# Sums of products in bursts of four groups, six product slots and a 4096-byte DMA scratch, in a bilinear recommender tower

### Which function is being tuned?

```python
e = jnp.stack([tbl_f[ids[:, f]] for f in range(40)], axis=1)          # 2048 x 40 x 32
iidx, jidx = jnp.triu_indices(40, k=1)
z = jnp.einsum('bpd,pde,bpe->bp', e[:, iidx, :], bilinear_matrices, e[:, jidx, :])
h = jnp.concatenate([z, dense_ctx], axis=1)                            # 2048 x 796
h = jnp.maximum(h @ W_top1 + b_top1, 0.0)                              # 512
h = jnp.maximum(h @ W_top2 + b_top2, 0.0)                              # 256
y = h @ W_top3
```

### What does the change do?

The sums are done four groups at a time, after steps 5, 9, ..., 53 on the four groups that end two steps back, and the last three after the end of the chunk. `prod` gets six slots instead of four, and the scratch that is set aside for DMA descriptors becomes 4096 bytes a partition.

```diff
-PROD_RING = 4
+PROD_RING = 6
+BURST = 4
@@ TensorE, chunk(): at the end of each step
-                    if step % 2 == 0:
-                        for g in (step - 3, step - 2):
-                            if g >= 0:
-                                sum_pairs(c, g)
+                    if step % BURST == 1 and step > BURST:
+                        for g in range(step - BURST - 1, step - 1):
+                            sum_pairs(c, g)
+                    if step == NG + 1:
+                        for g in range(NG // BURST * BURST, NG):
+                            sum_pairs(c, g)
@@ kernel()
-    nc = bacc.Bacc("TRN2", target_bir_lowering=False, num_devices=1)
+    nc = bacc.Bacc("TRN2", target_bir_lowering=False, num_devices=1, dynamic_dma_scratch_size=4096)
```

### What did one profiled run look like?

One profiled execution on the slowest core, in us unless ns is written; L12 is line 12 of the kernel. 1 busy time (PEld: TensorE's weight loads), 2 busy tenths in 40 slices (PEclk: granted clock), 3 DMA queues, 4 the chain that ended last, 5 costly groups with the idle time before them and its releaser, 6 DMA issues.

```text
span 850.2 us, 16304 instructions
## 1 busy us (share of the span) xinstructions
PE 716.6 (84%) x6128; PEld 489.5 (58%) x6128; DVE 602.0 (71%) x635; ACT 244.4 (29%) x532; POOL 615.6 (72%) x644
## 2 busy tenths in 40 slices
PE   0267897889977998789978999779997799888999
PEld 0245555566655665566645676546765566565666
DVE  3679995579845896568954798458984589637882
ACT  4553322222222222322322223223232222222211
POOL 6777777777777777777777777777777777777710
PEclk9979998899989999989998999999998899989999
DMA  6752301000000001000010000100010000100000
GB/s 222 242 152 60 124 16 20 14 14 15 17 20 14 14 15 25 14 15 15 14 22 14 15 14 15 23 15 14 15 23 14 14 15 14 21 14 14 15 5 1
DMA packets 29018, 28.46 MB, mean 33 GB/s; under 512 B 12296, under 2 KB 24720, under 8 KB 28944
## 3 DMA queue, kind: packets, MB, share of 16 engines
q0 software_dynamic: 20480, 10.53, 6.8%
q1 hardware_dynamic: 8464, 16.89, 6.1%
HBM read 27.36 MB, written 0.01 MB: 32 GB/s over the span
## 4 chain that ended last, share of the span: by engine, by line
POOL 68%; issue 22%; PE 9%; DMA 1%; POOLq 0%; DVE 0%; ACT 0%
POOL E L331 68%; PE z_ps L387 3%; PE t_ps L376 3%; PE turn_ps L425 1%; PE mlp_ps L408 1%; PE mlp_ps L425 1%; DMA E<-in_tbl,idx 1%; PE t_ps L471 0%; PE turn_ps L362 0%; PE turn_ps L354 0%; DMA idx<-in_ids 0%; POOLq L326 0%; DVE prod L611 0%; POOLq L327 0%; PE t_ps L476 0%
## 5 line engine op out<-in xcount | busy, mean ns | idle before, releaser
L331 POOL DMA_INDIRECT E<-in_tbl,idx x640 | 615.4, 962 | 197.0 <-issue 194.1
L611 DVE TENSOR_TENSOR prod<-t_ps,X 128x1024 f32<-128x1024 f32 (+1 forms) x440 | 501.3, 1172 | 135.5 <-PE t_ps L376 131.1
L376 PE MATMUL t_ps<-S,W 128*128 128x256 f32 x1680 | 326.4, 319 | 5.1 <-DVE prod L611 3.6
L376 PEld LDWEIGHTS t_ps<-S,W 128*128 128x128 f32 x1680 | 249.7, 200 | 74.3 <-issue 37.3
L387 PE MATMUL z_ps<-prod,pick 128*32 128x256 f32 x3360 | 246.7, 397 | 1.3 <-DVE prod L611 1.3
L510 ACT ACTIVATE S<-turn_ps 128x512 fp32r<-128x512 f32 (+1 forms) x160 | 93.9, 587 | 266.9 <-PE turn_ps L362 266.9
L387 PEld LDWEIGHTS z_ps<-prod,pick 128*32 128x32 f32 x3360 | 92.6, 111 | 76.8 <-DVE prod L611 8.0
L408 PE MATMUL mlp_ps<-z,stage 128*128 128x256 f32 x392 | 125.1, 415 | 8.4 <-ACT h L520 7.5
L354 PE MATMUL turn_ps<-ident,E 128*128 128x128 f32 x160 | 37.6, 321 | 104.5 <-DMA E<-in_tbl,idx 94.0
L362 PE MATMUL turn_ps<-HL,spread 128*128 128x256 f32 x320 | 85.6, 350 | 12.2 <-ACT S L510 6.2
L354 PEld LDWEIGHTS turn_ps<-ident,E 128*128 128x128 f32 x160 | 18.3, 151 | 131.8 <-issue 89.9
(11 more groups left out here) (26 smaller groups left out, 90.4 us busy)
## 6 DMA issues: line engine op xcount, KB each, us to landing
stage<-in_m SPq DMA_DIRECT2D x26, 480.0 KB, 4.6
E<-in_tbl,idx POOLq DMA_INDIRECT x640, 2.3
stage<-in_w SPq DMA_DIRECT2D x1, 1792.0 KB
dense<-in_dense SPq DMA_DIRECT2D x8, 128.0 KB, 2.1
stage<-in_w SPq DMA_DIRECT2D x1, 512.0 KB
idx<-in_ids SPq DMA_DIRECT2D x8, 40.0 KB, 1.7
prod<-in_spread SPq DMA_DIRECT2D x1, 256.0 KB, 2.8
out_y<-y SPq DMA_DIRECT2D x8, 1.0 KB
```

What stands on the lines that cost most here:

```text
L331: pool.indirect_dma_start(out=E[:, J % E_RING, bt, s * EMB:(s + 1) * EMB], out_offset=None, in_=tables[f], in_offset=bass.IndirectOffsetOn ...
L376: last = pe.matmul(t_ps[:, g % 2, a, :], W[:, end - P:end], S[:, PER * I + a, :], start=True, stop=True)
L611: nc.vector.tensor_tensor(prod[:, g % PROD_RING, 0:n, :], t_ps[:, g % 2, 0:n, :], X[:, X_SLOT[J], :].unsqueeze(1).broadcast_to([P, n, CHUNK]),
```

### How fast was the old version?

| | |
|---|---|
| time, median of three runs (lowest, highest) | 851.98 us (851.06, 853.11) |
| span of the profiled execution | 850.2 us |
| TensorE matmuls busy | 716.6 us (84%) |
| VectorE busy | 602.0 us (71%) |
| GpSimd busy | 615.6 us (72%) |
| ScalarE busy | 244.4 us (29%) |
| granted TensorE clock, 60 to 820 us | 0.95 |
| granted TensorE clock, 780 to 851 us | 1.00 |

### What happened to the run time?

The edit cost 1.1% of the run time.

The changed kernel took 861.09 us (median of four, 859.25 to 863.04) against 852.1 us before (851.06 to 853.11): a ratio of 1.0112, 95% interval 1.0095 to 1.0128 (the two medians alone give 1.0106). By the medians it is 9.0 us slower, just above the top of the predicted range. The profiled execution took 860.3 us, with a span of 858.5 us, 8.3 us more than before.

What follows compares the result with a forecast made beforehand. GpSimd's gathers were taken to bound the kernel, TensorE its last stretch: 6.2 us for bursts, some 2 back, 0.5 less for final sums, about 1 of lag, put at about +4.5, so 856.5 us (850.5 to 861.0).

Steps and rivals of the forecast that it cites:

- main mechanism: In the last stretch on TensorE, t_ps has two buffers, so VectorE idles about 1.0 us per burst of four groups.
- Gathers bound the kernel, and earlier chunks hide the loss: GpSimd's 640 gathers of 962 ns bound the kernel; earlier chunks also run slower, but the gathers hide it.
- The smaller scratch is free: The smaller descriptor scratch costs the gathers nothing: landing in 2.31 us, issued every 1.26 us, only about two in flight.
- Four groups take 6.0 us in bursts and 5.14 in pairs: Last 29 groups, behind the gathers: four groups take 6.0 us instead of 5.14, 6.2 us in all.
- Turns and spreads now partly fall into TensorE's waits (some 2 us back): Last stretch: turns and spreads partly fall into times when TensorE waits, giving some 2 us back.
- The sum: All terms of the forecast together: about +4.5 us for the kernel.
- shorter final sums: End of the kernel: the final sums after the last transform shrink by 0.5 us.
- About 1 us of lag from the block before: Start of the last stretch: about 1 us of lag is brought from the block before.
- The way to the other side: Last stretch: VectorE isn't starved and TensorE's 0.34 us per four groups reaches the end, 2.4 us, so 849.6 us; faster 0.17.

### Why was the prediction too small, with its main mechanism right?

The prediction was 856.5 us, 850.5 to 861.0, "slower" at 0.75; measured were 861.09 against 852.1 us.

**Main cause.** While TensorE does 1.86 us of sums in one piece, it fills neither of the two buffers that feed VectorE; VectorE uses them up and then stands still for 1.5 us per burst. In the last chunk, from the turn of block 7 on, TensorE no longer waits for gathers, and nothing hides that. The numbers: pairs of sums with all the rest of the change took 851.42 us; bursts of three 857.66; bursts of four 861.09, which is 9 to 10 us above pairs. With bursts in every chunk but the last the kernel took 851.64 us; with bursts only from group 24 of the last chunk on, 858.47. With half of the multiplies left out, bursts cost 3.6 us over pairs (853.54 against 849.91) instead of 9.7.

**Gathers bound the kernel, and earlier chunks hide the loss: right.** With bursts in the first seven of the eight chunks and pairs in the last the kernel took 851.64 us, against 851.24 us before.

**The smaller scratch is free: right.** 851.42 us with it, against 851.19 us without. Its gathers took a larger share of the DMA engines' time (8.1% against 6.8%) at a median landing of 2.4 us against 2.3, still about two in flight, and GpSimd's gaps between gathers were issue gaps as before (194.1 us in all). The Trainium skill (DMA: Bandwidth & Descriptors, SWDGE vs HWDGE vs iDMA) says that these descriptors' rings lie in a carved-out part of SBUF, and by SBUF — State Buffer (SBUF size: 192, 224, or 256?) that part is 16 KiB a partition. No run here shows the size of that part, or how small it may get before a gather waits.

**Four groups take 6.0 us in bursts and 5.14 in pairs: nearly right, by two errors that cancel, which was luck.** Measured were 6.14 to 6.16 and 5.15. I took 1.25 us for a multiply from a timeline row of three; without pauses four take 4.62 us, so 1.16 each. And I gave VectorE 2.0 us of work ahead when the last transform before the burst is done. It has 1.47: its three multiplies end at 831.03 + 3.49 = 834.52, and that transform ended at 833.05. A transform that had to wait for its buffer takes 0.74 us and not 0.5; in the trace its first weight load waits too. Idle is then 1.5 us, not 1.0. Over seven bursts the difference to pairs is 7.0 us instead of the predicted 6.2.

**"Turns and spreads now partly fall into TensorE's waits (some 2 us back)": this step failed.** The prediction took 2 us off for the turning and spreading of blocks, which should fall into times when TensorE waits for VectorE anyway. From 794.00 to 839.62 us, seven bursts took 45.6 us: 7 x 6.15 = 43.1 and 2.6 us for turns, spreads and their waits. With pairs, 28 groups took 832.86 - 794.13 = 38.7: 7 x 5.15 = 36.0 and 2.7. At most 0.1 us came back. One turn did fall into a wait whole, at 823.24 us, and its burst took 6.16 us. But one spread now waits for ScalarE to empty `turn_ps` (0.61 us), and twice a block's two tails, on VectorE, stand ahead of a multiply for which TensorE waits. The other bursts with such work in them took 6.4 to 7.1 us.

**The sum.** Predicted for the last stretch: 6.2 for the bursts, less 2.0 for turns and spreads and 0.5 for shorter final sums, so 3.7 us. Measured: 45.6 - 38.7 - 0.43 = 6.5 us, where 0.43 is the final sums (1.43 against 1.86 us), as predicted. Of the missing 2.8 us, 1.9 is what didn't come back and 0.8 the bursts. With 1 us of lag the predicted terms add up to 4.7 us, which was put down as about 4.5.

**"About 1 us of lag from the block before": 1.8 to 2.7 us.** It is how much later the turn of block 7 in the last chunk starts: 795.86 us, against 794.10 before and 793.21 with all of the change but the order of the sums. By the times it is 861.09 - 858.47 = 2.6 us, the second being the kernel with bursts from group 24 of the last chunk on. I had thought of it as slower work alone. The traces show two more things at block 5 of the last chunk. The kernels with sums in pairs had done their sums before they waited for that gather; the burst kernel waits 2.75 us with a burst still to do behind it, since TensorE works in order. And behind the wait its clock fell. Windows of the changed kernel (us, busy and instructions of PE, PEld, DVE, ACT, POOL, granted clock, DMA share, GB/s):

```profile
770.00:772.00 2.00, 0.06 (x1) 0.00 (x0) 1.53 (x2) 0.07 (x1) 1.67 (x2) 1.00 0.15 21
772.00:773.00 1.00, 0.18 (x1) 0.19 (x2) 0.00 (x0) 0.00 (x0) 0.69 (x2) 0.79 0.07 9
773.00:774.00 1.00, 1.00 (x6) 1.00 (x6) 0.00 (x0) 0.46 (x2) 0.70 (x2) 0.50 0.04 7
775.00:776.00 1.00, 1.00 (x10) 0.40 (x12) 0.97 (x2) 0.00 (x0) 0.94 (x1) 0.50 0.12 16
776.00:777.00 1.00, 1.00 (x23) 0.66 (x19) 0.49 (x2) 0.00 (x0) 0.74 (x1) 1.00 0.11 16
```

At 0.50, which is 1.2 of 2.4 GHz, the turn, transform, MLP product and sums took 0.69, 0.85, 0.85 and 2.26 us instead of 0.44, 0.47, 0.43 and 1.86: 1.45 us. The kernel before had a clock of 1.00 at that block (772 to 780 us). The Trainium skill (TensorE: Matmul & The Clock Gate, Loop structure matters more than you think) warns that a long DMA wait between matmuls lets the next ones run cold; the trace agrees, 0.50 behind the idle time from 770.07 to 772.82 us. No experiment separated the deferred sums from the clock, so how the lag splits between them stays open.

**The way to the other side** was that VectorE would not run out of work and TensorE's saving of 0.34 us per four groups would reach the end (849.6 us). Even with half of the multiplies left out it did not: four groups took 5.09 us, against 5.15 in pairs, since two of the four transforms together took 1.21 us and not 0.94, behind a weight load that waited for VectorE. That kernel took 853.54 us.

### What carries over to other kernels?

When a producer fills two buffers for a consumer, any other work that it does in one piece, together with the next fill, must be shorter than what the consumer still holds at that moment. Here VectorE held 1.47 us of work; pairs of sums take 1.00 us and the next transform 0.67, and it paused for 0.2 us; three groups take 1.43 us, less than the 1.47, and yet it paused for 0.66 to 1.11 us, as the transform comes on top. A saved switch (0.34 us per four groups here) is small against a consumer's pause (1.5 us). More slots behind the consumer (`prod`) didn't help here (851.42 us with six and pairs), because the buffers that run out lie ahead of it (`t_ps`). In an in-order engine, work that could be done before a long wait for data had better stand before it in the program; no run tried that alone. And where gathers bound the body of a kernel, the order of work matters in the part where the engine no longer waits for them, and a little before it.

### What did the runs show of the hardware?

- At a clock of 1.00 four transform matmuls took 0.47 us right behind other work, 0.67 behind sums, and 0.74 when their first weight load had to wait for a semaphore of VectorE.
- A clock of 0.50 was seen behind an idle time of 2.75 us, and in one execution from 798 us on (0.67, then 0.50) behind idle times of TensorE of 0.54, 0.22 and 0.49 us. In the kernel before the clock stayed at 1.00 behind an idle time of 1.60 us.
- With the 4096-byte scratch and six slots the gathers' packets filled 7.9 to 8.8% of the DMA engines' time instead of 6.8%, with the same bytes and packets and no effect on the time. Whether the scratch or the new places in SBUF cause it wasn't tried.
